# A fused AdaLN attention and ternary FFN block: three rounded products for the values and for w_out, with new engine orders

### What is the reference?

```python
xn  = rms_norm(x, g_norm) * (1.0 + scale) + shift        # scale, shift = emb @ W_emb + b_emb
qkv = xn @ W_qkv                                         # 512 -> 3 * 512, 16 heads of 32
q, k = rms_norm(q, g_q), rms_norm(k, g_k)
attn = softmax(q @ k.T * d ** -0.5)
o = attn @ v
y = o + o @ W_out
h = silu(bitlinear(y, w1)) * bitlinear(y, w3)            # 512 -> 1408
return x + bitlinear(h, w2)                              # 1408 -> 512
# bitlinear: activations rounded to 8 bits by row, weights to -1, 0, 1 by their mean absolute value
```

### What does the change do?

The values are no longer a step of their own: `qa` and `qb` now run for a third part (k = 16 to 23) too, so `w_hi` and `w_lo` are made for all twelve pieces of w_qkv instead of eight. `proj` becomes `ph` (two rounded products) and `pl` (one), with `wo_hi`, `wo_lo` (four pieces of 128x512 each) and `o_hi`, `o_lo` (four pieces of 128x256 each) made ahead of them. All orders, banks and takers are new; tile 1 runs ahead of tile 0 in the FFN. The diff, cut to its core:

```diff
     "sp": """
-        load_x 1 / load_emb 2 / load_x 0 / load_emb 1 / load_qkv 2 / load_emb 0 / load_qkv 4 / load_qkv 6 / load_emb 3
-        load_qkv 7 / load_qkv 5 / load_ffn 6 / load_qkv 3 / load_qkv 0 / load_qkv 1 / load_ffn 3 / load_qkv 11
...
+        load_x 0 / load_x 1 / load_emb 2 / load_qkv 4 / load_emb 0 / load_qkv 6 / load_emb 3 / load_qkv 2 / load_qkv 0
+        load_emb 1 / load_qkv 3 / load_qkv 7 / load_qkv 1 / load_qkv 9 / load_qkv 8 / load_qkv 11 / load_qkv 10
+        load_qkv 5 / load_ffn 2 / load_out 0 / load_ffn 3 / load_ffn 0 / load_ffn 1 / load_ffn 7 / load_ffn 4
...
     "pool": """
-        x_lo 2 / x_lo 1 / w_lo 5 / w_hi 1 / w_lo 1 / eye 0 / eye 3 / eye 1 / round 1 / round 3 / round 2 / round 7
-        round 4 / round 5 / round 6 / round 10 / round 9
+        w_lo 6 / x_lo 3 / w_lo 11 / w_lo 10 / wo_lo 2 / wo_hi 3 / wo_hi 1 / wo_lo 3 / wo_lo 0 / wo_lo 1 / round 0
+        round 1 / round 3 / round 2 / round 6 / round 7 / round 4 / round 5 / o_lo 1 / o_lo 0 / round 11 / round 9
+        round 8
...
     "pe": """
...
-        pv 3 / st 0 / total 0 / den 3 / den 2 / st 1 / den 0 / pv 2 / pv 0 / den 1 / pv 1 / proj 3 / proj 2 / proj 1
-        proj 0 / total 2 / proj 7 / proj 5 / proj 4 / turn_y 0 / proj 6 / gate_up 2 / gate_up 0 / gate_up 3 / gate_up 1
-        turn_y 1 / gate_up 4 / gate_up 5 / gate_up 6 / gate_up 11 / gate_up 10 / gate_up 7 / gate_up 8 / gate_up 9
-        turn_h 2 / turn_h 0 / gate_up 12 / turn_h 1 / gate_up 13 / out 2 / out 1 / out 0 / turn_h 6 / turn_h 5
-        turn_h 4 / out 6 / out 5 / turn_h 3 / out 4 / out 3
+        st 2 / den 1 / st 3 / pv 0 / den 2 / pv 1 / den 3 / pv 2 / pv 3 / total 2 / pl 5 / ph 4 / ph 5 / pl 4 / ph 6
+        ph 7 / pl 6 / pl 7 / ph 2 / ph 1 / ph 0 / pl 1 / ph 3 / pl 3 / turn_y 1 / pl 0 / pl 2 / gate_up 12 / gate_up 10
+        gate_up 13 / gate_up 11 / gate_up 8 / gate_up 9 / gate_up 6 / turn_y 0 / gate_up 7 / gate_up 0 / gate_up 2
+        gate_up 1 / gate_up 3 / turn_h 5 / gate_up 4 / gate_up 5 / turn_h 3 / turn_h 4 / out 5 / turn_h 6 / out 3
+        out 4 / turn_h 0 / out 6 / turn_h 1 / turn_h 2 / out 0 / out 2 / out 1
...
-        w_qkv_hi = sb("w_qkv_hi", [P, 2, KC, 512], F32R)
+        w_qkv_hi = sb("w_qkv_hi", [P, 3, KC, 512], F32R)
...
+        with nc.sbuf_tensor("wout_raw", [P, KC, D], F32) as wout_raw:
+            pass
+        wout_lo = sb("wout_lo", [P, KC, D], F32R)
+        wout_hi = sb("wout_hi", [P, KC, D], F32R)
...
-                elif name == "v":
...
-                    ins = pe.matmul(bank[BANK[use]][:, :], x_mod[:, c, t * P:(t + 1) * P], w_qkv_raw[:, 2, c, :], start=first,
-                                    stop=last)
...
-                elif name == "proj":
+                elif name in ("ph", "pl"):
...
-                    ins = pe.matmul(bank[BANK[use]][:, :], o_t[:, c, t * P:(t + 1) * P], wout_raw[:, c, :], start=first,
-                                    stop=last)
+                    at_ = slice(t * P, (t + 1) * P)
+                    pe.wait_ge(*made("wo_hi", c))
+                    if name == "ph":
+                        pe.wait_ge(*made("o_hi", 2 * (c // 2) + t))
+                        pe.matmul(bank[BANK[use]][:, :], o_hi[:, c, at_], wout_hi[:, c, :], start=first, stop=False)
+                        pe.wait_ge(*made("wo_lo", c))
+                        ins = pe.matmul(bank[BANK[use]][:, :], o_hi[:, c, at_], wout_lo[:, c, :], start=False, stop=last)
+                    else:
+                        pe.wait_ge(*made("o_lo", 2 * (c // 2) + t))
+                        ins = pe.matmul(bank[BANK[use]][:, :], o_lo[:, c, at_], wout_hi[:, c, :], start=first, stop=last)
```

More of the change, by code:

```diff
@@ L26 @@
 W2_PIECES = [(0, 3), (3, 6), (6, 9), (9, 11)]
+SUMMED = ()
 PARTS = [(0, 0, 512), (0, 512, 512), (0, 1024, 384), (1, 0, 512), (1, 512, 512), (1, 1024, 256), (1, 1280, 128)]
@@ L38 @@
+        load_emb 1 / load_qkv 3 / load_qkv 7 / load_qkv 1 / load_qkv 9 / load_qkv 8 / load_qkv 11 / load_qkv 10
+        load_qkv 5 / load_ffn 2 / load_out 0 / load_ffn 3 / load_ffn 0 / load_ffn 1 / load_ffn 7 / load_ffn 4
+        load_ffn 6 / load_ffn 5 / load_ffn 8 / load_ffn 10 / load_ffn 9 / load_ffn 11 / store 3 / store 2 / store 1
+        store 0
     """,
     "pool": """
-        x_lo 2 / x_lo 1 / w_lo 5 / w_hi 1 / w_lo 1 / eye 0 / eye 3 / eye 1 / round 1 / round 3 / round 2 / round 7
@@ L46 @@
[L46 to L50, removed]
+        square_x 0 / rs_x 0 / keep_e 2 / w_hi 4 / w_hi 6 / mod_x 0 / w_hi 2 / x_hi 3 / w_hi 3 / w_hi 7 / w_hi 1
@@ new lines @@
+        mod_x 1 / x_hi 1 / w_hi 9 / w_hi 8 / square 0 / w_hi 11 / square 1 / w_hi 5 / rs_qk 0 / w_abs 2 / square 3
+        square 2 / keep_qk 1 / rs_qk 1 / keep_qk 0 / wo_hi 2 / w_abs 3 / keep_v 1 / wo_hi 0 / w_abs 0 / keep_qk 3
+        w_abs 1 / keep_v 0 / w_abs 7 / keep_m 0 / w_abs 4 / w_abs 6 / exp 1 / exp 3 / w_abs 5 / exp 2 / exp 0 / exp 6
+        exp 4 / exp 7 / exp 5 / exp 11 / exp 8 / exp 9 / exp 10 / exp 12 / exp 13 / exp 14 / exp 15 / clip 6 / o_hi 1
+        w_abs 11 / o_hi 0 / o_hi 3 / table 0 / round 10 / round_y 1 / clip 11 / keep_y 1 / clip 10 / silu 6 / silu 5
@@ L51 @@
+        round_y 0 / silu 4 / clip 9 / silu 3 / clip 8 / silu 0 / silu 1 / round_h 4 / bf_h 5 / round_h 3 / round_h 6
+        bf_h 3 / silu 2 / keep_h 5 / keep_h 3 / keep_h 4 / keep_h 6 / round_h 1 / bf_h 1 / keep_h 1
     """,
     "dve": """
[L53 to L55 removed]
@@ L56 @@
[L56 to L60, removed]
@@ L61 @@
-        round_h 1 / mul 5 / mul 3 / bf_h 2 / hmax 3 / hmax 5 / mul 4 / hmax 4 / mul 6 / h_pre 1 / hmax 6 / h_scale 1
-        round_h 6 / round_h 4 / bf_h 5 / bf_h 4 / keep_h 6 / keep_h 5 / bf_h 3 / add 0 / out_scale 1 / add 1 / add 3
-        add 2
+        vecs 0 / square_x 1 / picks 0 / newton_x 0 / norm_x 1 / norm_x 0 / mod 2 / mod_x 2 / w_lo 4 / keep_e 0 / x_hi 2
+        x_lo 2 / mod 0 / x_hi 0 / x_lo 0 / keep_e 3 / w_lo 2 / w_hi 0 / mod 3 / w_lo 0 / mod_x 3 / keep_e 1 / mod 1
+        w_lo 3 / w_lo 1 / x_lo 1 / w_lo 7 / w_lo 9 / w_lo 8 / reduce 0 / reduce 1 / w_lo 5 / w_hi 10 / newton 0 / norm 1
@@ new lines @@
+        norm 0 / reduce 3 / reduce 2 / eye 0 / eye 1 / eye 2 / eye 3 / newton 1 / norm 3 / norm 2 / max 5 / max 7
+        max 4 / max 6 / max 0 / keep_qk 2 / max 3 / max 2 / mean 0 / max 1 / max 13 / max 14 / max 12 / max 15 / max 10
+        max 8 / max 11 / max 9 / clip 3 / keep_m 1 / clip 0 / clip 1 / clip 2 / mean 1 / w_abs 8 / w_abs 10 / turn_d 0
+        w_abs 9 / scale_o 1 / scale_o 0 / turn_d 1 / scale_o 3 / mean 2 / scale_o 2 / o_lo 3 / o_hi 2 / clip 7
+        y_scale 1 / o_lo 2 / clip 4 / bf_y 1 / clip 5 / y_more 1 / y_scale 0 / mul 6 / mul 5 / hmax 6 / hmax 5 / bf_y 0
@@ L64 @@
+        y_more 0 / mul 4 / keep_y 0 / hmax 4 / mul 3 / hmax 3 / h_pre 1 / h_scale 1 / round_h 5 / mul 0 / bf_h 4
+        hmax 0 / mul 1 / bf_h 6 / hmax 1 / mul 2 / h_pre 0 / hmax 2 / h_scale 0 / round_h 0 / bf_h 0 / round_h 2
+        bf_h 2 / keep_h 0 / out_scale 1 / keep_h 2 / out_scale 0 / add 3 / add 2 / add 1 / add 0
     """,
     "pe": """
-        warm 28 / emb 2 / warm 5 / sum_e 2 / warm 10 / emb 1 / warm 9 / turn_x 2 / turn_x 1 / turn_x 0 / sum_e 1 / emb 0
-        qb 4 / qb 5 / turn_x 3 / sum_e 0 / qa 4 / qa 5 / qa 12 / qa 13 / emb 3 / qb 9 / qb 8 / qa 9 / sum_e 3 / qb 13
@@ L73 @@
-        turn_y 1 / gate_up 4 / gate_up 5 / gate_up 6 / gate_up 11 / gate_up 10 / gate_up 7 / gate_up 8 / gate_up 9
-        turn_h 2 / turn_h 0 / gate_up 12 / turn_h 1 / gate_up 13 / out 2 / out 1 / out 0 / turn_h 6 / turn_h 5
-        turn_h 4 / out 6 / out 5 / turn_h 3 / out 4 / out 3
+        warm 28 / emb 2 / warm 4 / sum_e 2 / turn_x 0 / turn_x 1 / turn_x 2 / warm 4 / emb 0 / warm 5 / sum_e 0
+        turn_x 3 / qa 12 / qa 13 / emb 3 / qb 13 / qb 9 / qb 8 / qa 9 / sum_e 3 / qa 5 / qb 4 / qa 4 / qb 5 / emb 1
@@ new lines @@
+        qb 12 / qa 0 / sum_e 1 / qb 0 / qa 1 / qb 1 / qa 7 / qa 6 / qb 6 / qb 3 / qb 2 / qa 2 / qb 7 / qb 14 / qa 3
+        qb 15 / qa 15 / qb 19 / qa 14 / qa 22 / qa 11 / qa 23 / qa 10 / qb 10 / qb 11 / qb 17 / qa 8 / qb 18 / qa 19
+        turn_qk 1 / qb 16 / turn_qk 0 / qb 23 / qa 17 / qb 21 / qa 21 / qa 16 / smax 1 / qa 18 / qb 22 / qb 20 / smax 0
+        turn_qk 3 / turn_qk 2 / qa 20 / total 0 / smax 3 / turn_m 0 / smax 2 / st 0 / turn_m 1 / st 1 / total 1 / den 0
+        st 2 / den 1 / st 3 / pv 0 / den 2 / pv 1 / den 3 / pv 2 / pv 3 / total 2 / pl 5 / ph 4 / ph 5 / pl 4 / ph 6
@@ L90 @@
 BANKS = {
[L91 to L95, removed]
+    "emb": [0, 5, 0, 5], "sum_e": [0, 5, 0, 5], "turn_x": [1, 2, 3, 3], "qkv": [6, 1, 4, 0, 5, 2],
+    "turn_qk": [1, 6, 1, 7], "smax": [2, 6, 4, 0, 1, 6, 3, 7, 7, 0, 5, 4, 1, 7, 2, 3],
+    "st": [3, 1, 2, 6, 1, 4, 7, 5, 7, 0, 2, 6, 6, 4, 5, 1], "turn_m": [6, 0], "pv": [0, 1], "den": [3, 6],
+    "proj": [1, 6], "total": [0, 0, 0], "turn_y": [1, 6], "gate_up": [3, 3, 1, 1, 4, 5, 3, 4, 3, 5, 0, 4, 6, 5],
+    "turn_h": [5, 0, 1, 1, 0, 3, 5], "out": [5, 3],
 }
@@ L103, in uses_of @@
```

(91 more changed lines are left out.)

12 lines of the change are left out of this document (1 added, 11 removed).

### What did one profiled run look like?

How to read it: one execution, slowest core, us unless ns; L and a number is a source line. 1 busy time by engine, 2 the same in 40 slices (tenths; PEclk the granted TensorE clock), 3 DMA queues, 4 the chain that set the end, 5 groups by cost and what they waited for, 6 DMA issues and landing times.

```text
span 85.3 us, 1848 instructions; the slowest of 8 cores (82.9 to 85.3 us)
## 1 busy us (share of the span) xinstructions
PE 76.7 (90%) x610; PEld 45.9 (54%) x610; DVE 63.3 (74%) x154; ACT 56.2 (66%) x92; POOL 20.6 (24%) x24
## 2 busy tenths in 40 slices
PE   4986789999999999999759999899999999999950
PEld 3763546858888555546647656453443466464510
DVE  3031078695499967989999889949995899999840
ACT  4100414535958985485788899999577999997700
POOL 5000002406072000000014069499629300000000
PEclk9999999999999999999999999999999999999999
DMA  1999999999999999999989993000000000000033
GB/s 12 234 173 297 310 303 364 311 278 367 338 364 302 337 352 343 300 330 315 292 301 347 294 335 121 10 0 0 0 0 0 0 0 8 0 4 0 4 119 123
DMA packets 5192, 16.17 MB, mean 190 GB/s; under 512 B 576, under 2 KB 1216, under 8 KB 5056
## 3 DMA queue, kind: packets, MB, share of 16 engines
q1 hardware_dynamic: 5040, 15.99, 58.6%
q10 hardware_dynamic: 144, 0.07, 0.7%
HBM read 15.54 MB, written 0.52 MB: 188 GB/s over the span
## 4 chain that ended last, share of the span: by engine, by line
PE 70%; DMA 13%; DVE 4%; issue 4%; ACT 3%; SPq 2%; DVEq 1%; ACTq 0%
DMA emb_sb<-in_w_emb 13%; PE bank L728 9%; PE bank L741 9%; PE bank L769 8%; PE bank L651 7%; PE bank L791 6%; PE bank L639 5%; PE bank L633 4%; PE bank L635 4%; PE bank L677 4%; PE bank L701 4%; DVE top L919 4%; PE bank L663 2%; PE bank L777 2%; ACT gate L563 1%
## 5 line engine op out<-in xcount | busy, mean ns | idle before, releaser
L449 POOL TENSOR_SCALAR w_int<-w_raw,w_scale 128x1408 int16<-128x1408 f32 (+1 forms) x9 | 13.4, 1499 | 7.7 <-DVE w_scale L960 4.0
L919 DVE TENSOR_REDUCE top<-bank 128x2 f32<-128x512 f32 x16 | 9.9, 683 | 1.1 <-PE bank L677 1.0
L769 PE MATMUL bank<-w_raw,y_t 128*128 128x512 bf16 (+3 forms) x56 | 10.2, 333 | 0.0
L532 ACT ACTIVATE junk<-w_raw 128x1408 int8<-128x1408 f32 x7 | 9.6, 1376 | 0.9 <-DMA w_raw<-in_w 0.6
L592 PE MATMUL bank<-ones 128*128 128x256 bf16 x52 | 8.1, 322 | 1.1 <-DVE ones L1066 1.1
L523 ACT ACTIVATE probs_t<-bank 128x512 f32<-128x512 f32 x16 | 8.4, 606 | 1.0 <-PE bank L710 0.9
L948 DVE TENSOR_REDUCE abs_part<-w_raw 128x1 f32<-128x1536 f32 (+2 forms) x5 | 8.0, 1600 | 0.4 <-DMA w_raw<-in_w 0.4
L651 PE MATMUL bank<-w_qkv_raw,x_mod 128*128 128x512 f32 x16 | 8.1, 606 | 0.0
L543 ACT ACTIVATE w_raw<-w_int 128x1408 bf16<-128x1408 int16 (+2 forms) x6 | 8.0, 1349 | 0.0
L741 PE MATMUL bank<-wout_raw,x_mod 128*128 128x512 f32 x16 | 7.7, 612 | 0.0
L769 PEld LDWEIGHTS bank<-w_raw,y_t 128*128 128x128 bf16 x56 | 4.9, 97 | 5.0 <-ACT y_t L554 0.7
(11 more groups left out here) (118 smaller groups left out, 143.5 us busy)
## 6 DMA issues: line engine op xcount, KB each, us to landing
w_raw<-in_w SPq DMA_DIRECT2D x8, 704.0 KB, 17.1
w_qkv_raw<-in_w_qkv SPq DMA_DIRECT2D x12, 256.0 KB, 14.5
w_raw<-in_w SPq DMA_DIRECT2D x3, 768.0 KB, 8.1
emb_sb<-in_w_emb SPq DMA_DIRECT2D x4, 512.0 KB, 10.0
wout_raw<-in_w_out SPq DMA_DIRECT2D x1, 1024.0 KB, 20.0
x_in<-in_x SPq DMA_DIRECT2D x2, 256.0 KB, 5.9
w_raw<-in_w SPq DMA_DIRECT2D x1, 512.0 KB, 11.0
out<-x_in SPq DMA_DIRECT2D x4, 128.0 KB, 1.7
```

What stands on the lines that cost most here:

```text
L449: pool.tensor_scalar(int_piece(k), flat(src), w_scale[:, m:m + 1], 0.0, ALU.mult, ALU.add)\
L532: act.activation(junk[:, n % 2, 0:flat(src).shape[1]], flat(src), ACT.Abs, accum_out=abs_part[:, k:k + 1]).then_inc(READY[name]["act"], 1)
L769: ins = pe.matmul(bank[BANK[name, k]][:, 0:width], y_t[:, q, t * P:(t + 1) * P], w[:, q, lo:lo + width], start=(q == 0), stop=(q == KC - 1))
L919: dve.tensor_reduce(top[:, half, t, HD * r:HD * r + 2], halves(bank[BANK["smax", k]][:, :]), AX.X, ALU.max, negate=True).then_inc(empty[BA ...
```

### How long did it take before?

| | before |
|---|---|
| median of 3 runs (lowest to highest) | 86.94 us (86.83 to 87.24) |
| the profiled execution's own time | 87.03 us |
| its span, slowest core (all cores) | 85.3 us (82.9 to 85.3) |
| TensorE (PE) busy | 76.7 us, 90% |
| VectorE (DVE) busy | 63.3 us, 74% |
| ScalarE (ACT) busy | 56.2 us, 66% |
| GpSimd (POOL) busy | 20.6 us, 24% |
| granted TensorE clock, by core | 0.998 to 1.0 |
| the chain that ended last, by engine | PE 70%, DMA 13%, DVE 4%, issue 4%, ACT 3% |

### Faster or slower?

Run time went up by 5.3%.

The changed kernel took 91.47 us (median of 4, 90.94 to 92.30) against 86.88 us for the kernel before on the same chip: a ratio of 1.053, with a 95% interval of 1.044 to 1.061. It is slower by 4.6 us. In every execution the device time is the longest span of the eight cores and 1.7 to 1.9 us more, so the number is made by the slowest core.

A forecast was written before the change was run, and what follows sets the result against it. The prediction took TensorE to set the pace where the change acts, from about 14 to 38 us and 54 to 72 us. Its sum was 86.9 - 3.5 - 1.0 + 1.4 = 83.8 us, range 81.8 to 86.3 us.

The forecast's parts named there:

- I give back 1.4 us: Added rounding and rests, mostly off the path: longer chain to the first `ph` and last-stage waits add 1.4 us.
- The strongest way to the other side: VectorE and ScalarE set the pace, pieces come late, giving 88.5 us; slower by over 0.5% had chance 0.10.
- Eight steps of each kind give back 3.5 us: Values and projection: three rounded products replace plain passes on TensorE, saving 8 x 0.18 + 8 x 0.26 us.
- The start gains 1.0 us: First product of queries: 1.75 MB instead of 2.25 MB moves ahead of its embedding transfer; up to 1.6 us, counted 1.0.

### Why was the prediction wrong?

The forecast was 83.8 us, 3.1 us faster; the kernel came out at 91.47 us, 4.6 us slower. Two steps failed. The sum took the clock of TensorE for given, and its fall is 2.7 of the 4.6 us. And the term for what the new work costs, "I give back 1.4 us", was far too small: on cores that kept their clock the change was 1.9 us slower and not 3.1 us faster. These 5.0 us, this term and the gains that did not arrive, are the larger part of the 7.7 us between forecast and result: by these numbers the kernel would have been slower than before without any fall of the clock.

**The main cause of the slowdown was no term of the sum: the clock of TensorE.** The forecast read all its prices at the granted clock of 1.00 of the page before. In the kernel before, TensorE was idle for at most 1.0 us at a stretch ahead of the first embedding product. The change loads both tiles of x ahead of that embedding piece, behind the same 28 warm-up products, and TensorE then stood idle for 1.1 to 3.1 us at 6 to 9 us. On three of eight profiled cores the clock fell to 0.50 behind it, for 7 to 11 us; another two fell at 41 us. The three had the longest spans, 88.2 to 90.5 us, where the cores of full clock had 85.4 to 87.0 us. Two runs show that the idle stretch makes this fall. With 22 more warm-up products ahead of the first embedding product the changed kernel had no early fall on any of the eight profiled cores, and took 90.09 us on a chip where the kernel before took 89.11 us (1.015 times, 1.006 to 1.024). And when the one transfer was moved in the kernel before, which has none of the rest of the change, seven of eight profiled cores fell and it took 91.56 us on that chip, 1.032 times its own time (1.023 to 1.042). The Trainium skill states in "TensorE: Matmul & The Clock Gate", section "Part 1: The HAM clock gate", that the hardware gates this clock by recent activity; the traces agree, with the clock at 0.50 behind the idle stretch and at 1.00 where it was filled.

**"The strongest way to the other side", VectorE and ScalarE setting the pace for 88.5 us, is what the cores of full clock did.** Their median span was 86.2 us against 84.3 us; with the 1.8 us by which the device time stands above the longest span that is about 88 us, an estimate. So 1.9 of the 4.6 us are of this kind, and the other 2.7 us, by difference, come with the cores that fell. The forecast gave a slowdown of over 0.5% a chance of 0.10.

**"Eight steps of each kind give back 3.5 us": half right.** A rounded product took 0.23 us, as forecast, in both places. For the projection (2.1 us forecast) the gain is real: it took 6.5 us instead of 8.1 us, and with plain products put back the cores of full clock took 2.0 us longer. For the values (1.4 us forecast) it is at most 0.5 us, by the run with plain products for the values put back: between 26 and 50 us TensorE isn't what the kernel waits for, as it idles 4.8 us there instead of 1.5 us.

**"The start gains 1.0 us": not borne out.** The forecast read the wait on one core, the one on which the first product of the queries began last (14.9 us). Over all eight cores that product began at 12.7 to 14.9 us before. After the change it began at 12.3 to 13.9 us on the five cores without an early fall: 0.2 us less by the medians, with some cores earlier and some later. On the three cores that fell early it began at 16.0 to 16.6 us. The same new order of transfers opened the idle stretch, so it cost more than it won.

**"I give back 1.4 us": mis-sized.** Between the first product of the queries and the last for the maxima, the cores of full clock took 29.1 to 30.1 us instead of 27.3 to 28.5 us, about 2 us more, although up to 1.4 us of passes were saved there. On core 7 the chain runs over VectorE's late pieces of w_qkv into the normalisation, and over sums of absolute weights that TensorE and the exponentials now wait behind. From there to the projection another 1.0 us was lost, and 0.6 us in the last stage. Together that is 3.6 to 5 us, an estimate, according to whether the saved passes are counted in. The forecast looked for this loss behind the attention and in the last stage; most of it lies ahead of them. That the new orders make this, and not the pieces alone, is argued from the chain: with the pieces of the values left out again the time did not come back. Which step of the lists does it was not isolated.

**What stays open.** The fall at about 41 us follows a wait of TensorE of about 1.2 us in a stretch that is thin on the whole. With that wait filled none of eight cores fell there, but beside a comparison with one of eight this shows little, and the long thin stretch may be as much the cause. It is the smaller matter: the two cores with this fall alone had 85.9 and 86.9 us, within the range of the cores of full clock. How much the early fall alone adds to the device time was not measured: the changed kernel with 22 more warm-up products ran on another chip than the changed kernel itself, and its filling held up the start. Why some cores with the same wait kept their clock is open too.

### What carries over to other kernels?

A granted clock of 1.00 in the page before is a result of how that kernel keeps TensorE busy, not a property of the chip: when a change moves the first transfers, add up TensorE's idle time in that stretch before counting on any duration read at full clock. On eight cores the metric is the slowest, so an idle stretch that slows only a few cores in each execution is paid in every execution. A start that waits for a transfer is to be read on every core: here it spread over 2.2 us between the cores of one execution, more than the gain that was forecast. And a saved pass is worth its time only where TensorE has no wait behind it: count the waits of the stage that the new work will lengthen, and not only the free time of the other engines over the span.

### What did the runs show of the hardware?

- The clock fell behind idle time that was neither long nor in one piece: 2.1 us on core 6 of the changed kernel, three waits of 1.7, 0.8 and 0.6 us on a core of the changed kernel with its first embedding piece ahead of the second tile of x, and one wait of 1.4 us on a core of the changed kernel with 22 more warm-up products and plain values. It did not do so every time: cores 0 and 2 of the changed kernel idled over 2 us and kept their clock, and so did a core of the kernel before with one transfer moved, after 2.9 us.
- Once low, it stayed low for 3 to 11 us while TensorE had work (9.98 of 10 us on core 6), and a rounded product took 0.43 us of the chain instead of 0.23 us. A stretch of 2 us without work cost that core 3.5 to 5 us of span against the cores that kept their clock (90.5 us against 85.4 to 87.0 us).
- What a low clock costs depends on what TensorE holds up. Low for 7 to 11 us from 8 to 10 us on, it came with spans of 88.2 to 90.5 us; low for some 4 us in the stretch at 41 us, where TensorE is not what the kernel waits for, with 85.9 and 86.9 us, no more than at full clock.
- The cores of one die did not fall together, and not the same ones in each execution; the three chips differed too, the kernel before having 0 of 8, 15 of 56 and 5 of 56 cores under 0.994 on them.
